# Integer weights brought as f16 by GpSimd's transfers, and two fills moved behind the transposes

**Trace summary.** The page is one execution under the profiler, slowest core; times in us unless marked ns, Lnnn a source line. Parts: engine busy times, 40 slices in busy tenths (PEclk is TensorE's granted clock), DMA queues, the critical chain, the costliest instruction groups (busy, mean ns, idle before and its releaser), DMA issues.

```text
span 98.0 us, 2497 instructions; the slowest of 8 cores (97.2 to 98.0 us)
## 1 busy us (share of the span) xinstructions
PE 90.5 (92%) x1015; PEld 54.4 (55%) x1015; DVE 64.3 (66%) x104; ACT 58.6 (60%) x79; POOL 39.9 (41%) x40
## 2 busy tenths in 40 slices
PE   5996989999999799999999899999999999999930
PEld 3784734846576244444455465455477734669910
DVE  2349887769969859998997996666882200535220
ACT  5012879988999380449998497966546476810000
POOL 6996000499702999079122729995000000000000
PEclk9999999999999999999999999999999999999999
DMA  2959999430050002688300010374100000000032
GB/s 62 176 188 286 319 279 340 176 107 0 7 214 0 0 0 64 206 288 295 129 0 7 1 54 7 110 264 183 39 0 0 8 0 0 7 0 0 7 128 93
DMA packets 5509, 9.91 MB, mean 101 GB/s; under 512 B 744, under 2 KB 2296, under 8 KB 5496
## 3 DMA queue, kind: packets, MB, share of 16 engines
q1 hardware_dynamic: 5496, 9.72, 30.9%
HBM read 4.46 MB, written 0.52 MB: 51 GB/s over the span
## 4 chain that ended last, share of the span: by engine, by line
PE 63%; ACT 11%; POOL 8%; DVE 7%; DMA 5%; issue 3%; SPq 0%; ACTq 0%; POOLq 0%; DVEq 0%
PE ps_m L936 14%; PE ps_ot L954 10%; PE ps_w L783 6%; PE ps_w L855 6%; PE ps_w L775 5%; PE ps_ot L855 5%; DMA x_in<-in_x 5%; PE ps_w L877 4%; PE ps_m L797 2%; POOL amp_work L281 2%; PE ps_ot L808 2%; PE ps_m L893 2%; POOL dot_part L306 2%; PE ps_w L893 2%; POOL w_f L393 2%
## 5 line engine op out<-in xcount | busy, mean ns | idle before, releaser
L537 ACT ACTIVATE probs<-ps_m 128x1024 f32<-128x1024 f32 x20 | 19.9, 1023 | 9.7 <-PE ps_m L797 9.6
L808 PE MATMUL ps_ot<-still 128*128 128x256 bf16 x110 | 16.4, 304 | 1.1 <-POOL still L366 1.1
L808 PEld LDWEIGHTS ps_ot<-still 128*128 128x128 bf16 x110 | 11.5, 109 | 4.8 <-POOL still L366 1.1
L657 DVE TENSOR_REDUCE row_max<-ps_m 128x2 f32<-128x768 f32 (+2 forms) x17 | 13.7, 836 | 0.0
L936 PE MATMUL ps_m<-stacks 64*128 64x512 f16 (+3 forms) x128 | 12.1, 298 | 0.1
L954 PE MATMUL ps_ot<-probs,v_all 128*32 128x512 f32 (+3 forms) x128 | 10.7, 440 | 0.0
L676 DVE STREAM_TRANSPOSE w_f<-ps_ot 128x512 f32<-128x512 f32 x4 | 2.9, 715 | 9.9 <-PE ps_ot L954 9.9
L775 PE MATMUL ps_w<-x_hi,w_f 128*128 128x512 f16 x32 | 8.9, 380 | 0.3 <-issue 0.3
L936 PE MATMUL ps_m<-strips 64*128 64x512 f16 (+3 forms) x64 | 7.6, 296 | 0.0
L657 DVE TENSOR_REDUCE row_max<-ps_w 128x2 f32<-128x1024 f32 (+2 forms) x7 | 6.2, 911 | 1.7 <-PE ps_w L797 1.6
L936 PEld LDWEIGHTS ps_m<-stacks 64*128 64x128 f16 x128 | 4.5, 94 | 4.7 <-issue 2.2
(11 more groups left out here) (128 smaller groups left out, 189.9 us busy)
## 6 DMA issues: line engine op xcount, KB each, us to landing
stacks<-cs_part SPq DMA_DIRECT2D x8, 256.0 KB, 2.5
stacks<-dot_part SPq DMA_DIRECT2D x4, 256.0 KB, 2.7
stacks<-cs_part SPq DMA_DIRECT2D x8, 128.0 KB, 2.1
probs<-in_w_gate SPq DMA_DIRECT2D x1, 768.0 KB, 9.7
probs<-in_w_down SPq DMA_DIRECT2D x1, 768.0 KB, 11.3
probs<-in_w_up SPq DMA_DIRECT2D x1, 768.0 KB, 12.3
x_in<-in_x SPq DMA_DIRECT2D x2, 256.0 KB, 3.9
strips<-dot_part SPq DMA_DIRECT2D x4, 128.0 KB, 2.2
```

What stands on the lines that cost most here:

```text
L537: act.activation(probs[:, q, f], m_banks(s), ACT.Exp, scale=SCORE).then_inc(exp_done, 1)
L657: ins = dve.tensor_reduce(row_max[:, j, q, qt, f % 2::2], m_banks(s)[:, :, c0:c1], AX_X, ALU.max)
L808: pe.matmul(ps_o[:, half * S // 2:(half + 1) * S // 2], still[:, 0:P], still[:], start=True, stop=True)
```

**Old kernel.**

| | before |
|---|---|
| median of 3 runs, us | 100.15 |
| profiled execution, us | 99.92 |
| its span on the slowest core, us | 98.0 (cores 97.2 to 98.0) |
| TensorE busy | 90.5 us (92%) |
| VectorE busy | 64.3 us (66%) |
| ScalarE busy | 58.6 us (60%) |
| GpSimd busy | 39.9 us (41%) |
| moved by the queue of SyncE | 9.72 MB |
| chain that ended last | PE 63%, ACT 11%, POOL 8%, DVE 7%, DMA 5% |

**Reference program.**

```python
xn = _layernorm(x)                       # x: 512 x 256 for each core
q, k, v = split(xn @ Wq), split(xn @ Wk), split(xn @ Wv)      # 16 heads of 16
amp(t) = softplus(t) / sqrt(mean(softplus(t)**2, -1) + 1e-6)
q_phi, k_phi = pi * tanh(split(xn @ Wqp)), pi * tanh(split(xn @ Wkp))
scores = (q . k + lam * (amp(q)cos(q_phi) . amp(k)cos(k_phi)
                         + amp(q)sin(q_phi) . amp(k)sin(k_phi))) / 4
attn = softmax(causal(scores)) @ v       # lam = 0.5 * tanh(lambda_raw), per head
gate, up = xn @ (w_gate/127).T, xn @ (w_up/127).T             # int32 weights, 256 -> 768
out = x + attn @ Wo + (silu(gate) * up) @ (w_down/127).T
```

**Change tried.** CV:0, CV:1 and CV:2 move to the head of the list and to GpSimd as transfers from the int32 weights in HBM to f16 tiles; SyncE's three loads of them and VectorE's three casts go. They stand behind still and the two identities, and ahead of the fills of strips (IN:0, IN:1) and the first mask (IM:0). The second mask (IM:1) and the fill of v_all (IN:2) now stand behind T:1 in the list. SQ:0.0, a step of GpSimd, stands before T:1. The masks get semaphores of their own. The rest of the diff (a Tanh form of the gate, the choice of banks) is code that this order does not use: every FG step is taken as "S", and FG:1, 3 and 5 have the same banks as before.

```diff
-    LN WU:65.5 WU:0.7 WU:67.3 WU:21.4 WU:69.1 W:0 WU:35.1 T:0 WU:56.1 SQ:0.0 T:1 W:1 WU:7.2 W:3 WU:68.1 WU:46.1 WU:29.1
-    TQ:0.0 W:4 AB:0.0 AB:0.1 SQ:0.1 EL:0.2 TQ:1.0 TQ:1.1 HI:0.0.0 HI:0.0.1 QK:0 W:2 TQ:0.1 QK:1 WU:62.3 WU:15.2 WU:58.1
-    CV:0 WU:30.2 AA:0.2 EL:1.2 WU:25.1 LO:0.0.2 WU:70.3 AB:1.2 RR:0.2 LW:0 CS:0.2.2 MS:0.0 MS:0.1 WU:66.1 TRIG CV:1
...
+    SH CV:0 CV:1 CV:2 IN:0 IN:1 IM:0 LN WU:65.5 WU:0.7 WU:67.3 WU:21.4 WU:69.1 W:0 WU:35.1 T:0 WU:56.1 SQ:0.0 T:1 IM:1 IN:2
+    W:1 WU:7.2 W:3 WU:68.1 WU:46.1 WU:29.1 TQ:0.0 W:4 AB:0.0 AB:0.1 SQ:0.1 EL:0.2 TQ:1.0 TQ:1.1 HI:0.0.0 HI:0.0.1 QK:0 W:2
+    TQ:0.1 QK:1 WU:62.3 WU:15.2 WU:58.1 WU:30.2 AA:0.2 EL:1.2 WU:25.1 LO:0.0.2 WU:70.3 AB:1.2 RR:0.2 LW:0 CS:0.2.2 MS:0.0
+    MS:0.1 WU:66.1 TRIG CS:0.1.2 WU:48.1 LW:1 M:0.0.4 HI:0.1.2 HI:1.0.2 PP:0 GG:0.0 AA:1.2 PB:0.0 PB:0.1 LW:2 LT SC:0.1.2
+    GG:0.1 SC:0.2.0 WU:52.1 WU:20.1 M:0.0.0 SC:0.2.1 V HI:0.2.2 WU:38.1 LK WU:64.1 M:0.1.0 M:0.0.3 BR FG:0 M:0.0.1 FG:1
...
+    "CV:0": "D", "CV:1": "D", "CV:2": "D", "IN:0": "G", "IN:1": "G", "W:0": "V", "SQ:0.0": "G", "IN:2": "G",
...
+        def fill(eng, s):
+            if s[1] == 2:
+                eng.memset(v_all[:], 1.0).then_inc(ones_ready, 1)
+            else:
+                eng.memset(strips[:, :, :, s[1], :].bitcast(I32), SHIFT_WORD if s[1] == KEY else 0).then_inc(strips_ready[s[1]], 1)
...
-            sp.wait_ge(strips_ready, 2)
+            for z in (KEY, QRY):
+                sp.wait_ge(strips_ready[z], 1)
...
-            pool.memset(strips[:, :, :, KEY, :].bitcast(I32), SHIFT_WORD).then_inc(strips_ready, 1)
-            pool.memset(strips[:, :, :, QRY, :].bitcast(I32), 0).then_inc(strips_ready, 1)
-            pool.memset(mask_m[:], 0.0).then_inc(masks_ready, 1)
-            pool.wait_ge(masks_ready, 4)
-            pool.affine_select(out=mask_m[:], in_=mask_m[:], compare_op=ALU.is_ge, fill=-BIG, base=ROW,
-                               pattern=[[-ROW, 3], [1, P]], channel_multiplier=-1).then_inc(masks_ready, 1)
-            pool.memset(mask_s[:], 0.0).then_inc(masks_ready, 1)
-            pool.wait_ge(masks_ready, 6)
-            pool.affine_select(out=mask_s[:], in_=mask_s[:], compare_op=ALU.is_ge, fill=-BIG, base=-ROW,
-                               pattern=[[ROW, 3], [-1, P]], channel_multiplier=1).then_inc(masks_ready, 1)
-            pool.memset(v_all[:], 1.0).then_inc(ones_ready, 1)
             for s in order:
                 k = s[0]
-                if k == "W" and takes(s, "G"):
+                if k == "IN" and takes(s, "G"):
+                    fill(pool, s)
+                elif k == "IM":
+                    mask, ready, base, step = ((mask_m, mask_m_ready, ROW, -1), (mask_s, mask_s_ready, -ROW, 1))[s[1]]
+                    pool.memset(mask[:], 0.0).then_inc(ready, 1)
+                    pool.wait_ge(ready, 1)
+                    pool.affine_select(out=mask[:], in_=mask[:], compare_op=ALU.is_ge, fill=-BIG, base=base,
+                                       pattern=[[step * ROW, 3], [-step, P]], channel_multiplier=step).then_inc(ready, 1)
+                elif k == "W" and takes(s, "G"):
...
-                        pe.wait_ge(masks_ready, 5)
+                        pe.wait_ge(masks_ready, 3)
+                        pe.wait_ge(mask_m_ready, 2)
...
-                            pe.wait_ge(masks_ready, 7)
+                            pe.wait_ge(mask_s_ready, 2)
```

More of the change, by code:

```diff
@@ L23 @@
 SHIFT_WORD = 0x4C004C00
+EXP_TANH_SET = "exp_and_others"
 EXACT = 2048.0
@@ L29 @@
 ORDER = """
-    LN WU:65.5 WU:0.7 WU:67.3 WU:21.4 WU:69.1 W:0 WU:35.1 T:0 WU:56.1 SQ:0.0 T:1 W:1 WU:7.2 W:3 WU:68.1 WU:46.1 WU:29.1
-    TQ:0.0 W:4 AB:0.0 AB:0.1 SQ:0.1 EL:0.2 TQ:1.0 TQ:1.1 HI:0.0.0 HI:0.0.1 QK:0 W:2 TQ:0.1 QK:1 WU:62.3 WU:15.2 WU:58.1
-    CV:0 WU:30.2 AA:0.2 EL:1.2 WU:25.1 LO:0.0.2 WU:70.3 AB:1.2 RR:0.2 LW:0 CS:0.2.2 MS:0.0 MS:0.1 WU:66.1 TRIG CV:1
-    CS:0.1.2 CV:2 WU:48.1 LW:1 M:0.0.4 HI:0.1.2 HI:1.0.2 PP:0 GG:0.0 AA:1.2 PB:0.0 PB:0.1 LW:2 LT SC:0.1.2 GG:0.1 SC:0.2.0
-    WU:52.1 WU:20.1 M:0.0.0 SC:0.2.1 V HI:0.2.2 WU:38.1 LK WU:64.1 M:0.1.0 M:0.0.3 BR FG:0 M:0.0.1 FG:1 HH:0 WU:57.2
@@ L35 @@
[L35 to L39, removed]
@@ L40 @@
-    HL:5 S:0.1.4 PV:1.1 M:1.1.4 PV:1.2 S:1.0.0 OX:1 NS:1.1 HL:4 DN:0 S:1.0.1 S:1.0.2 ST:1.1 DN:1 OT:0 S:1.0.3 S:1.0.4
-    PV:2.0 S:1.1.0 PV:2.1 S:1.1.1 S:1.1.2 PV:2.2 S:1.1.3 OX:2 S:1.1.4 PV:3.0 PV:3.1 PV:3.2 DN:2 OX:3 OT:1 DN:3 OP:0.0
-    OP:1.0 Y:0 OP:0.1 OP:1.1 Y:1"""
-TAKES = {
[7 rows of a table removed]
+    SH CV:0 CV:1 CV:2 IN:0 IN:1 IM:0 LN WU:65.5 WU:0.7 WU:67.3 WU:21.4 WU:69.1 W:0 WU:35.1 T:0 WU:56.1 SQ:0.0 T:1 IM:1 IN:2
+    W:1 WU:7.2 W:3 WU:68.1 WU:46.1 WU:29.1 TQ:0.0 W:4 AB:0.0 AB:0.1 SQ:0.1 EL:0.2 TQ:1.0 TQ:1.1 HI:0.0.0 HI:0.0.1 QK:0 W:2
@@ new lines @@
+    TQ:0.1 QK:1 WU:62.3 WU:15.2 WU:58.1 WU:30.2 AA:0.2 EL:1.2 WU:25.1 LO:0.0.2 WU:70.3 AB:1.2 RR:0.2 LW:0 CS:0.2.2 MS:0.0
+    MS:0.1 WU:66.1 TRIG CS:0.1.2 WU:48.1 LW:1 M:0.0.4 HI:0.1.2 HI:1.0.2 PP:0 GG:0.0 AA:1.2 PB:0.0 PB:0.1 LW:2 LT SC:0.1.2
+    GG:0.1 SC:0.2.0 WU:52.1 WU:20.1 M:0.0.0 SC:0.2.1 V HI:0.2.2 WU:38.1 LK WU:64.1 M:0.1.0 M:0.0.3 BR FG:0 M:0.0.1 FG:1
+    HH:0 WU:57.2 LO:0.2.2 M:0.0.2 HL:1 NS:0.0 PP:1 LO:1.0.2 HL:0 M:0.1.1 HH:1 ST:0.0 M:0.1.4 FG:2 FG:3 M:0.1.2 LO:0.1.0
+    LO:0.1.1 PB:1.2 SC:1.1.0 SC:1.2.0 HL:2 HL:3 M:1.0.3 SQ:1.2 SC:1.1.1 HH:2 FG:4 FG:5 HH:3 SC:1.2.1 HH:5 CS:1.1.0 M:0.1.3
@@ new lines @@
+    GG:1.0 EXPS RR:1.0 WU:10.2 RR:1.1 MS:1.2 M:1.0.2 NS:0.1 WU:23.3 WU:3.1 WU:13.1 M:1.1.0 HI:1.1.0 CS:1.2.0 WU:24.1 ST:0.1
+    S:0.0.0 M:1.0.1 CS:1.1.1 S:0.0.1 S:0.0.2 GG:1.1 M:1.0.0 CS:1.2.1 S:0.0.3 PV:0.0 M:1.0.4 HI:1.1.1 HI:1.2.2 S:0.0.4
+    S:0.1.0 M:1.1.2 PV:0.1 HH:4 S:0.1.1 LO:1.1.0 LO:1.1.1 PV:0.2 S:0.1.2 NS:1.0 LO:1.2.2 OX:0 M:1.1.1 ST:1.0 PV:1.0 S:0.1.3
+    M:1.1.3 HL:5 S:0.1.4 PV:1.1 M:1.1.4 PV:1.2 S:1.0.0 OX:1 NS:1.1 HL:4 DN:0 S:1.0.1 S:1.0.2 ST:1.1 DN:1 OT:0 S:1.0.3
+    S:1.0.4 PV:2.0 S:1.1.0 PV:2.1 S:1.1.1 S:1.1.2 PV:2.2 S:1.1.3 OX:2 S:1.1.4 PV:3.0 PV:3.1 PV:3.2 DN:2 OX:3 OT:1 DN:3
@@ L53 @@
+    OP:0.0 OP:1.0 Y:0 OP:0.1 OP:1.1 Y:1"""
+TAKES = {
[8 rows of a table added]
     "HI:1.1.1": "A", "HI:1.2.2": "G", "HH:4": "A", "LO:1.1.0": "G", "LO:1.1.1": "G", "LO:1.2.2": "G", "ST:1.0": "A",
@@ L203, in phase_attention_and_ffn @@
         ident_ready, masks_ready, same_ready = sem("ident_ready"), sem("masks_ready"), sem("same_ready")
-        ones_ready, strips_ready = sem("ones_ready"), sem("strips_ready")
+        ones_ready, strips_ready = sem("ones_ready"), [sem(f"strips_ready{z}") for z in (KEY, QRY)]
+        mask_m_ready, mask_s_ready = sem("mask_m_ready"), sem("mask_s_ready")
         whi_ready = [sem(f"whi_ready{n}") for n in range(5)]
@@ L222, in phase_attention_and_ffn @@
         v_ready, v_stored = sem("v_ready"), sem("v_stored")
-        gate_ready, up_ready, silu_ready, h_ready = (sem(n) for n in ("gate_ready", "up_ready", "silu_ready", "h_ready"))
+        gate_ready, up_ready, silu_ready, gated, h_ready = (sem(n) for n in ("gate_ready", "up_ready", "silu_ready", "gated", "h_ready"))
         hhi_ready, hlo_ready = ([sem(f"{n}{k}") for k in range(NH)] for n in ("hhi_ready", "hlo_ready"))
@@ L243, in await_weight @@
             eng.wait_ge(ffn_hi[n], 16 if cast(n) else 1)
+        apart = [s for s in order[:order.index(("PV", 0, 0))] if s[0] == "FG"][1::2]
         def hidden(n):
-            return (ps_w, ps_ot)[n % 2]
+            return ps_ot if ("FG", n) in apart else ps_w
         def feature(j, m, z):
@@ L491, in _ @@
                     act.preload_act_table_set(EXP_SET)
+                elif k == "EXPX":
+                    act.preload_act_table_set(EXP_TANH_SET)
                 elif k == "PP":
@@ L518, in _ @@
                         act.wait_ge(hlo_ready[n - 2], 1)
-                    act.activation(silu[:, n % 2], hidden(n)[:, 0], ACT.Silu, scale=DEQ).then_inc(silu_ready, 1)
+                    if takes(s, "S"):
+                        act.activation(silu[:, n % 2], hidden(n)[:, 0], ACT.Silu, scale=DEQ).then_inc(silu_ready, 1)
+                    else:
+                        act.activation(silu[:, n % 2], hidden(n)[:, 0], ACT.Tanh, scale=DEQ / 2).then_inc(silu_ready, 1)
                 elif k == "HH" and takes(s, "A"):
@@ L551, in _ @@
         def _(dve):
[L552 to L556, removed]
             for s in order:
                 k = s[0]
-                if k == "W" and takes(s, "V"):
+                if k == "IN" and takes(s, "V"):
+                    fill(dve, s)
+                elif k == "SH":
+                    dve.wait_ge(ident_ready, 2)
+                    dve.tensor_reduce(of_head[:], ident[:].rearrange("p (o d i) -> p o i d", o=2, i=HU // 2), AX_X, ALU.add).then_inc(same_ready, 1)
+                    dve.wait_ge(same_ready, 1)
+                    dve.tensor_scalar(same_head[:].rearrange("p (o d i) -> p o d i", o=2, i=HU // 2),
+                                      of_head[:].unsqueeze(2).to_broadcast([P, 2, HD, HU // 2]), 1.0 / HD, None, ALU.mult).then_inc(same_ready, 1)
```

(20 more changed lines are left out.)

**Forecast.** Bound taken: up to 50 us a chain of GpSimd, ScalarE and TensorE, then TensorE. Sum: 100.15 + 2.06 (fills between squares) + 0.5 (transfer competition) = 102.7 us, range 101.2 to 104.6.

**Effect.** Slower: a run takes 8.5% more time than it did.

The kernel became slower: 108.18 us median (107.99 to 108.81, 4 runs) against 99.84 us for the kernel before (4 runs, one more than the three whose median is 100.15). The ratio is 1.0852, with a 95% interval of 1.0803 to 1.0901. The forecast was 102.7 us with an upper bound of 104.6; the loss is 8.3 us and not 2.6.

What follows compares the result with a forecast made beforehand.

Steps and rivals of the forecast that it cites:

- the term of 0.5 us for the competition among transfers: At the weight loads: integer weights starting ahead of most weights make Wk or x's second half later, an estimated 0.5 us.
- The fills between the two squares: On GpSimd: second mask and v_all fill end the first amplitude's second half-square 2.06 us later, moving the end equally.
- What stands behind the logarithm: ScalarE, logarithm to copy of v: no slack, so that copy and TensorE's work from there move by the same 2.06 us.
- The casts give nothing back: On VectorE: removing casts of 0.95, 1.11 and 1.37 us gains 0; no chain step waits for the last two.
- The rival: VectorE limits the stretch behind 20 us; 3.4 us fewer casts swallow the 2.06, leaving 99.6 us; no separate chance given.
- The strips fills behind three issues cost nothing: On GpSimd before the squares: strips fills and first mask behind three transfer issues cost 0, given 9.69 us idle.

**Why the prediction was wrong.**

The direction was right, the size was not: 102.7 us forecast, 108.18 measured against 99.84 before. The step that failed was the term of 0.5 us for the competition among transfers. A second one, the fall of TensorE's clock behind a long wait, was missing.

**The main cause is Wk, 5.9 us of the 8.3.** SyncE issues the load of Wk at 3.54 us in both kernels. It landed 7.9 us after its issue before the change and 13.8 us after it now, so that ScalarE waited 5.69 us for it instead of 0.3, and every engine stood still from 14 to over 17 us. The reason is a second queue with longer rows. Before, all loads stood in one queue and Wk ahead of the integer weights. Now GpSimd's queue, whose packets flow from 5.7 us on, competes, and 768 KB of it came in the time of 256 KB of SyncE's, as 6 KB rows to 2 KB rows. From 7 to 14 us 270 rows of the integer weights and 246 of SyncE's loads ended. Issued by GpSimd as plain int32, with no conversion, the integer weights made Wk just as late (13.5 us) and the kernel took 106.77 us. Cut into pieces of 2 KB, converted, they let Wk land in 8.6 us, with 532 rows to 517 in that time. With the same converting transfers held back until Wk had landed, and all fills ahead of them, the kernel took 99.73 us, 1.0018 (0.9975 to 1.0061) of the time before. The Trainium skill says in DMA: Bandwidth & Descriptors, Queues, rings and completion order, that each DMA engine takes turns between its queues at the boundaries of packets, which hold some number of descriptors. If packets of both queues hold equally many, shares go by bytes per descriptor; the nearly equal numbers of rows, at 6 KB and at 2 KB, agree with that.

**The clock took 1.3 to 1.8 us, and I had no term for it.** The wait left TensorE idle for 4.3 us, and its granted clock fell to 0.50 (1.2 GHz) from 18 to 24 us. The path from Wk's copy to the first logarithm grew from 10.94 to 13.34 us; 1.84 of these 2.40 lie ahead of TensorE's first head sum, in the stretch of the low clock. In the kernel with the transfers alone and the fills early, the three cores whose clock did not fall took 10.94 to 10.95 us for that path, the other five 11.55 to 13.76. With 32 idle products put into the wait of that kernel the clock stayed at 1.00 on all cores, the path of the slowest was 10.94 us again, and the time went from 107.61 to 106.26 us, although Wk came 1.7 us later there.

**The fills between the two squares: right mechanism, wrong size twice.** I said that the second mask and the fill of v_all delay the second square by 2.06 us and that the end moves by as much. They do stand in the way, for 2.2 us. But in the changed kernel only 0.56 us of it reached the path, since TensorE, late from its half clock, came to the head sums at 28.14 us, when the fills were nearly over (28.46). With the fills put back early the kernel still took 107.61 us, 0.6 us less, and the intervals overlap. Alone, with the old loads and casts, they cost far more than 2.06: 104.67 us against 99.70. The two cores of that run that kept their clock spanned 1.8 and 2.7 us more than before. On the slowest, whose clock fell to 0.50 from 24 to 30 us, it was 4.8, of which 2.9 are the later second square. Costs that each contain a fall of the clock do not add: 4.97 and 7.91 us alone, 8.34 together.

**What stands behind the logarithm: right.** I said that ScalarE has no slack between the logarithm and the copy of v. The logarithm came 8.32 us later (5.92 for Wk, 1.84 and 0.56), the copy of v 8.33, and the span grew by 8.1.

**The casts give nothing back: right.** VectorE lost its three casts (61.2 us busy instead of 64.3), and the kernel without them, with the transfers held back behind Wk, took 99.73 us. The rival, by which VectorE without its casts would swallow the delay, did not happen. Its 99.6 us held about 1 us that no term gave: without the 2.06 the sum is 100.65.

**"The strips fills behind three issues cost nothing": right here, but only because Wq and Wk were later still.** The issues took 1.8 us in all and the fills slid into the four steps in which VectorE normalises x (xn): they took 2.62 us and not 1.83. In the kernel with pieces of 2 KB, which needs nine issues, they took 3.98 us and TensorE idled 4.54 us for them. I had looked only at when the fills are needed.

**What to carry to other kernels.**

Moving a load to another engine's queue puts it beside everything that it used to stand behind: order inside a queue is a priority, and between queues long rows win, here three bytes to one. So hold a large, late-needed transfer back with a wait on the last urgent one; that wait, with GpSimd's fills put ahead of the transfers, took 107.61 us down to 99.73. And when a change makes TensorE wait for several us, add a term for the products behind the wait at half clock, or fill the wait.

**What the runs showed of the hardware.**

- Two busy queues moved about one row each in turn, whatever the rows' length: 270 rows of 6 KB to 246 of 2 KB from 7 to 14 us, and 532 to 517 when both had 2 KB.
- Conversion from int32 to f16 inside a transfer did not change the pace by more than the cores differ: on the slowest core Wk landed after 13.5 us with and without it, and the first integer weight after 8.9 and 8.7 us.
- A transfer issued by GpSimd starts late: issued at 2.54 us, the first packet began at 5.7 us in the changed kernel, and issued at 11.37 us, at 14.2 us in the one that waits for Wk. GpSimd spent 0.73 us on the first issue and 0.54 on each further one.
- GpSimd's fills and VectorE's work get in each other's way. The four steps that write the normalised x (xn) took 1.38 us with GpSimd idle (the kernel with only the two fills moved), 1.83 before, 2.62 after, and 3.98 and 4.54 with fills beside nearly all of them, while two strips fills took 3.56 to 3.64 us in every run. Where GpSimd came second it paid: its fill of v_all, begun at 20.42 us under a cast that ran from 20.28 to 21.29, took 1.84 us. On another core of that run the fill began first (20.19, the cast at 20.68): it took 1.03 us, and the cast 1.35 (1.01 on the first core). The Trainium skill says in SBUF — State Buffer, Who interferes with whom, that VectorE in one of its fast modes and GpSimd share a pair of ports, and that the one that issues second is blocked until the first ends; these rows agree with it.
- The fall of the clock is not the same on all cores of an execution, with the same program and nearly the same wait: with only the two fills moved, TensorE stood idle for 3.19 us on core 3, whose clock stayed at 1.00, and for 3.18 us on core 2, whose clock fell to 0.50. The cores span from 99.3 to 102.8 us. The metric takes the slowest, so a wait that risks the clock costs nearly its worst case.
